# Edge attention: the two-part score product in two passes, with queries and key blocks rebuilt by SyncE's transfers

## The chip, the cores and the metric

The program runs on one NeuronCore of a Trainium2 chip. The time is device microseconds for one launch of the whole program. Engines are named as the profile names them: PE is TensorE's matmul, PEld its weight load, DVE is VectorE, ACT ScalarE, POOL GpSimd and SP SyncE. SP computes nothing; it only issues transfers.

## What is computed

The reference is a chain of two graph layers with a mixture of experts behind each. 64 graphs of 128 nodes with 128 features go through a convolution-and-gate layer, a routed feed-forward layer, an attention over the adjacency, and a second attention with a routed feed-forward layer. The change touches only the first attention (`edge_attention`). As the kernel evaluates it, for each graph b and each of its 8 heads h of 16 features:

```
x  = layernorm(x)                          # per node
q, k, v = x @ W_q, x @ W_k, x @ W_v        # 8 heads of 16
s  = (q_h . k_h) / sqrt(16) + adj * W_e[h] # 128 x 128 per head
s  = where(adj == 0, -1e30, s)
x += softmax(s) @ v_h  ->  @ W_o
```

## The kernel before

`edge_attention` works through 16 groups (`g`) of 4 graphs. A group has 8 units (`u`): graph `u // 2`, and half `u % 2` of its heads, so one unit is 4 heads of one graph, a PSUM bank of 128 x 512. Each engine runs its own written-out order, and semaphores join them.

**One unit on PE** is `score` (the mask as a bf16 product with the identity, then the score product), then `turn` (four transposes of the probabilities of two units earlier), then `weigh` (probabilities times values, three units earlier). Both `turn` and `weigh` are full f32, which the trace shows as twice the instructions for `weigh` (x8 for the x4 in the program). The score product is done to nearly f32 precision with operands split in a high and a low part (type fp32r): `mm3` is three passes of 512 columns, q_hi by k_hi, q_hi by k_lo and q_lo by k_hi (lines 116 to 118).

**Four heads in one product.** The stationary operand is `q` of one graph, all 128 rows (8 heads x 16 features). The moving operand is `k_blocks`: for each head a 128-row block that is zero except in the 16 rows of that head, so four heads side by side come out of one pass over 512 columns.

**Who builds the blocks.** ACT writes `k_hi` and DVE writes `k_lo` (both in `k_split`, one buffer). Then SP copies, head by head, 16 rows of `k_split` into the diagonal block: 8 transfers per group (`blocks`, line 1179), each of 16 rows x 2 parts x 512 elements. `k_blocks` has two buffers. The zeros around the diagonal are written once, ahead of the loop.

**The order around it.** While group g is scored, PE, ACT and DVE prepare group g+1 in fixed slots: the query projection behind unit 0, ACT's `q_head` and DVE's `front_q` (`q_lo`) at unit 1, the key projection behind unit 2, ACT's `k_head` and DVE's `front_k` (`k_lo`) at unit 3, values behind unit 4. SP, per group, issues `load` (the adjacency) and then `blocks`. PE's `score` of unit 0 of a group waits for all of the group's blocks (semaphore `kb`). DVE's `unit` adds the edge term for four heads (line 1420) and takes the maxima (line 1424). POOL gathers the rows of a later group (line 1506). In the first group DVE waits for such a gather.

## Time and profile before

| | |
|---|---|
| median of three runs | 2033.31 us (2028.76 to 2036.88) |
| the profiled execution | 2038.34 us, of which the span is 2035.9 us |
| PE busy | 1604.5 us, 79% of the span |
| the first attention | about 816 to 1202 us of the span |
| one of its groups | 22.49 us, of which PE is busy 21.97, DVE 20.07, ACT 16.99 |

The span runs from the first to the last instruction; 2.4 us lie around it. PE's busy time overstates its work a little, since the ends of matmuls are modelled; the distance from start to start is the better measure of what a matmul costs. In a timeline a row gives the start in us, the duration in us, the engine and line, the operation with its tiles and shapes, and in brackets how long the engine stood idle before it and what released it. A transfer's row on SPq is the time in which SP issues it, not the time in which the data moves.

### The profile page before, as it was taken

What the parts mean: (1) busy time and instruction counts of PE and PEld (TensorE: products, weight loads), DVE (VectorE), ACT (ScalarE), POOL (GpSimd) and SP (SyncE); (2) the same over time, 40 slices, a digit from 0 to 9 for tenths busy, and PEclk for the clock granted to TensorE, in tenths of its full rate; (3) what the DMA queues carried; (4) which work ended last, traced back from release to release, by engine and by line L of the source; (5) the groups of instructions that cost most, each with busy time, mean ns of one, the idle gap of its engine ahead of it and who ended that gap; (6) DMA issues with size and microseconds to landing.
All of it is one profiled execution on the core that took longest, in us unless ns stands there. A gap on an engine that the chain in (4) does not pass through costs nothing. (4 is left out here: it accounts for less than half of the span.)

```text
span 2035.9 us, 31194 instructions
## 1 busy us (share of the span) xinstructions
PE 1604.5 (79%) x9011; PEld 1313.3 (65%) x9011; DVE 1335.1 (66%) x3613; ACT 984.0 (48%) x2200; POOL 1080.3 (53%) x999
## 2 busy tenths in 40 slices
PE   5899999999158871599999967888877468888880
PEld 4677777777146660488888865666666457666760
DVE  3567767766356662588899855777777457665654
ACT  1332332332046660477777746666666245554550
POOL 1144553553444436766666115576777547776761
PEclk9899999999579995799999978888888579999995
DMA  7864654551056642333333201111111144344237
GB/s 202 246 149 119 152 142 111 147 149 52 21 170 199 190 149 46 54 57 64 57 58 54 47 13 32 32 45 53 42 44 50 39 170 148 127 131 133 94 107 247
DMA packets 140749, 210.82 MB, mean 104 GB/s; under 512 B 24342, under 2 KB 83482, under 8 KB 137574
## 3 DMA queue, kind: packets, MB, share of 16 engines
q1 hardware_dynamic: 91414, 110.92, 20.9%
q0 software_dynamic: 49088, 97.56, 17.2%
q10 hardware_dynamic: 144, 1.11, 0.2%
q8 instruction: 47, 0.77, 0.2%
q14 instruction: 56, 0.46, 0.1%
HBM read 126.62 MB, written 91.53 MB: 107 GB/s over the span
## 5 line engine op out<-in xcount | busy, mean ns | idle before, releaser
L1506 POOL DMA_INDIRECT x_sb<-results,slot_at x128 | 198.6, 1552 | 63.7 <-issue 31.3
L787 POOL DMA_INDIRECT rows<-g_row,g_slot_i x128 | 128.1, 1001 | 177.2 <-DVE g_slot_i L660 141.2
L1337 ACT ACTIVATE a_probs<-a_scores,a_top 128x128 f32<-128x128 f32 x512 | 163.8, 393 | 89.8 <-DVE a_top L1424 88.1
L2471 POOL DMA_INDIRECT halves<-f_yr,f_xr x156 | 163.3, 1047 | 81.4 <-issue 41.2
L1420 DVE SCALAR_TENSOR_TENSOR a_scores<-a_adj,a_w_edge,a_bank 128x128 f32<-128x128 f32 x512 | 143.0, 341 | 50.3 <-PE a_bank L118 33.2
L116 PE MATMUL f_bank<-f_xt_hi,f_wt 128*128 128x512 f32 x312 | 134.3, 431 | 46.7 <-DMA f_wt<-w_dram,f_w_at 46.4
L2148 POOL DMA_INDIRECT rows<-a_row,a_slot_i x128 | 125.0, 977 | 36.0 <-issue 30.1
L2379 DVE TENSOR_TENSOR f_work<-f_work,f_bank 128x512 f32<-128x512 f32 x117 | 80.5, 688 | 96.9 <-PE f_bank L118 96.9
L118 PE MATMUL f_bank<-f_xt_hi,f_wt 128*128 128x512 f32 x312 | 126.6, 406 | 0.0
L117 PE MATMUL f_bank<-f_xt_lo,f_wt 128*128 128x512 f32 x312 | 126.0, 404 | 0.0
L1250 PEld LDWEIGHTS a_bank<-a_v_ones,a_probsT 128*128 128x128 f32 x1024 | 124.6, 192 | 0.1
L1250 PE MATMUL a_bank<-a_v_ones,a_probsT 128*128 128x17 f32 x1024 | 123.8, 254 | 0.0
L116 PE MATMUL a_bank<-a_k_blocks,a_q_hi 128*128 128x512 f32 x192 | 119.3, 621 | 0.0
L116 PE MATMUL g_bank<-g_h_hi,g_conv_hi 128*128 128x512 f32 x272 | 118.9, 437 | 0.0
L2335 ACT ACTIVATE f_work<-f_bank 128x512 f32<-128x512 f32 x117 | 70.0, 599 | 90.3 <-PE f_bank L118 90.3
L118 PE MATMUL g_bank<-g_h_hi,g_conv_lo 128*128 128x512 f32 x272 | 113.0, 415 | 0.0
L117 PE MATMUL g_bank<-g_h_lo,g_conv_hi 128*128 128x512 f32 x272 | 112.7, 414 | 0.0
L2341 ACT ACTIVATE f_h_hi<-f_work 128x512 fp32r<-128x512 f32 x117 | 74.0, 632 | 65.0 <-DVE f_work L2379 65.0
L116 PE MATMUL a_bank<-a_xc_hi,a_proj_hi 128*128 128x512 f32 x96 | 52.0, 541 | 65.2 <-DVE a_rot_a L2027 35.4
L116 PEld LDWEIGHTS f_bank<-f_xt_hi,f_wt 128*128 128x128 f32 x312 | 61.3, 196 | 63.0 <-DMA f_wt<-w_dram,f_w_at 51.6
L2383 DVE TENSOR_TENSOR f_h_lo<-f_work,f_h_hi 128x512 fp32r<-128x512 f32 x117 | 81.6, 697 | 24.8 <-ACT f_h_hi L2341 18.1
L974 DVE TENSOR_TENSOR f_h_lo<-f_h,f_h_hi 128x512 fp32r<-128x512 f32 x78 | 53.5, 687 | 62.6 <-ACT f_h_hi L956 62.6
(391 smaller groups left out, 4964.9 us busy)
## 6 DMA issues: line engine op xcount, KB each, us to landing
rows<-vacant SPq DMA_DIRECT2D x128, 260.0 KB
results<-f_yr SPq DMA_DIRECT2D x39, 256.0 KB, 2.0
w_dram<-g_split SPq DMA_DIRECT2D x32, 288.0 KB, 2.5
a_k_blocks<-a_k_split SPq DMA_DIRECT2D x128, 64.0 KB
a_k_blocks<-a_k_split SPq DMA_DIRECT2D x64, 128.0 KB
f_work<-halves SPq DMA_DIRECT2D x16, 512.0 KB, 4.7
g_raw<-in_w SPq DMA_DIRECT2D x16, 288.0 KB, 3.6
w_dram<-g_split SPq DMA_DIRECT2D x8, 513.5 KB, 4.6
```

Of the source, the lines that this page charges most:

```text
L116: t.matmul(out, w_hi, x_hi, start=start, stop=False)
L117: t.matmul(out, w_hi, x_lo, start=False, stop=False)
L118: return t.matmul(out, w_lo, x_hi, start=False, stop=stop)
L787: p.indirect_dma_start(rows, bass.IndirectOffsetOnAxis(ap=slot_i[:, par, k, b:b + 1], axis=0), row[:, par, b, k, :], None).then_inc(sent[p ...
L1250: i = t.matmul(p_o[b // 2][:, o:o + HD + 1], probsT[:, u % 2, bass.ts(h, N)], v_ones[:, par, b, head * VH // H, :], start=True, stop=True)
L1337: i = a.activation(probs[:, u % 2, bass.ts(h, N)], src[:, bass.ts(h, N)], ACT.Exp, bias=top[:, u % 2, h:h + 1])
L1420: i = v.scalar_tensor_tensor(scores[:, u % 2, bass.ts(h, N)], adj[:, par, b, :], w_edge[:, head:head + 1], p_s[u % 2][:, bass.ts(h, N)], A ...
L1506: p.indirect_dma_start(x_sb[:, GB * g + b, :], None, io['results0'], bass.IndirectOffsetOnAxis(ap=c['slot_at'][:, at:at + 1], axis=0), com ...
L2148: p.indirect_dma_start(rows, bass.IndirectOffsetOnAxis(ap=slot_i[:, par, k, b:b + 1], axis=0), row[:, par, b, k, :], None).then_inc(sent[p ...
L2379: v.tensor_tensor(h[:, u % 4, :], act[:, u % 4, :], p_up[u % 2][:, :], ALU.mult).then_inc(sg["h"], 1)
L2383: v.tensor_tensor(h_lo[:, u % HR, :], h[:, u % 4, :], f(h_hi[:, u % HR, :]), ALU.subtract).then_inc(sg["h_lo"], 1)
L2471: p.indirect_dma_start(halves, bass.IndirectOffsetOnAxis(ap=tile_row(n, b, D + 1, D + 2).bitcast(U32), axis=0), yr[:, n % YR, b, :], None, ...
```

## The change

The query is stacked. `q_both` holds, for one half of the heads (64 rows of q), q_hi in rows 0 to 63 and q_lo in rows 64 to 127. `k_blocks` for that half holds each head's 16 rows twice, once for either side. One pass with the high part of k then gives q_hi by k_hi plus q_lo by k_hi, and a second pass with the low part gives q_hi by k_lo plus q_lo by k_lo: two passes in place of three, and one more small product than before. SP builds both: a new function `queries` issues four transfers per group (64 rows x 512 elements each), and `blocks` issues 16 in place of 8, of the same shape as before. `q_hi` and `q_lo` have one buffer each in place of two; `q_both` has two. PE's unit 0 waits for `qb` (the queries) and `kb`. In SP's order `queries` stands between `load` and `blocks`. A list of semaphores that this function doesn't use is dropped (33 fewer in all), so that fewer are cleared behind it.

```diff
-        q_hi, q_lo = (sb('q_hi', [128, 2, W], F32R), sb('q_lo', [128, 2, W], F32R))
+        q_hi, q_lo = (sb('q_hi', [128, W], F32R), sb('q_lo', [128, W], F32R))
+        q_both = sb('q_both', [128, 2, HALVES, W], F32R)
-        k_blocks = sb('k_blocks', [128, 2, 2, H, GB, N], F32R)
+        k_blocks = sb('k_blocks', [128, 2, 2, HALVES, 4, GB, N], F32R)
...
-        KB = 16 * H
+        KB = 2 * 16 * H
...
                 for h in range(H):
                     rows = slice(HD * h, HD * h + HD)
-                    s.dma_start(f(k_blocks[rows, par, :, h, :, :]), f(k_split[rows, :, :]).rearrange('p s (b n) -> p s b n', b=GB)).then_inc(sg['kb'], 16)
+                    half, j = divmod(h, 4)
+                    for side in range(2):
+                        at = slice(64 * side + HD * j, 64 * side + HD * j + HD)
+                        s.dma_start(f(k_blocks[at, par, :, half, j, :, :]),
+                                    f(k_split[rows, :, :]).rearrange('p s (b n) -> p s b n', b=GB)).then_inc(sg['kb'], 16)
+
+            def queries(g, par):
+                s.wait_ge(sg['q_hi'], g + 1)
+                s.wait_ge(sg['q_lo'], g + 1)
+                if reached(g, -U - 1, U):
+                    s.wait_ge(sg['s_out'], rise(g, -U - 1, U))
+                if has(g - 1):
+                    s.wait_ge(sg['qb'], rise(g - 1, 4 * 16 - 1, 4 * 16))
+                for half in range(2):
+                    for side, part in enumerate((q_hi, q_lo)):
+                        s.dma_start(f(q_both[64 * side:64 * side + 64, par, half, :]),
+                                    f(part[64 * half:64 * half + 64, :])).then_inc(sg['qb'], 16)
...
                     load(g + 1, 1 - par)
+                    queries(g + 1, 1 - par)
                     blocks(g + 1, 1 - par)
...
                 if u == 0:
-                    t.wait_ge(sg['q_hi'], g + 1)
-                    t.wait_ge(sg['q_lo'], g + 1)
+                    t.wait_ge(sg['qb'], rise(g, 4 * 16 - 1, 4 * 16))
                     t.wait_ge(sg['kb'], rise(g, KB - 1, KB))
...
-                mm3(t, four(out), q_hi[:, par, nodes], q_lo[:, par, nodes], k_blocks[:, par, 0, heads, b, :], k_blocks[:, par, 1, heads, b, :], start=False).then_inc(sg['s_out'], 1)
+                q = q_both[:, par, half, bass.ts(b, N)]
+                t.matmul(four(out), q, k_blocks[:, par, 0, half, :, b, :], start=False, stop=False)
+                t.matmul(four(out), q, k_blocks[:, par, 1, half, :, b, :], start=False, stop=True).then_inc(sg['s_out'], 1)
...
             def q_head(g, par):
-                if reached(g, -U - 1, U):
-                    a.wait_ge(sg['s_out'], rise(g, -U - 1, U))
+                if has(g - 1):
+                    a.wait_ge(sg['qb'], rise(g - 1, 4 * 16 - 1, 4 * 16))
```

SP's queue for one group, inside the loop, stands like this before (`a_adj` is the adjacency, the rows that say ISA are waits):

```order
L1164 ISA
L1165 ISA
L1165 DMA a_adj<-in_adj 128x4x128
L1168 REGISTER_ALU
L1176 ISA
L1179 DMA a_k_blocks<-a_k_split 16x2x512 x8
L1183 ISA
```

and like this with the change:

```order
L1160 ISA
L1161 ISA
L1161 DMA a_adj<-in_adj 128x4x128
L1182 REGISTER_ALU
L1187 ISA
L1190 DMA a_q_both<-a_q_hi 64x512
L1190 DMA a_q_both<-a_q_lo 64x512
L1190 DMA a_q_both<-a_q_hi 64x512
L1190 DMA a_q_both<-a_q_lo 64x512
L1172 ISA
L1178 DMA a_k_blocks<-a_k_split 16x2x512 x16
L1195 ISA
```

The four query transfers have come in between the adjacency and the blocks, behind a wait of their own, and the eight block transfers are sixteen of the same shape.

On PE, unit 0 of a group and the query projection behind it stand like this before:

```order
L1229 MATMUL a_bank<-a_masked,a_ident_bf 128x512
L116 MATMUL a_bank<-a_k_blocks,a_q_hi 128x512
L117 MATMUL a_bank<-a_k_blocks,a_q_hi 128x512
L118 MATMUL a_bank<-a_k_blocks,a_q_lo 128x512
L1237 MATMUL a_bank<-ident,a_probs 128x128 x4
L1250 MATMUL a_bank<-a_v_ones,a_probsT 128x17 x4
L116 MATMUL a_bank<-a_xc_hi,a_proj_hi 128x512
```

and like this with the change:

```order
L1242 MATMUL a_bank<-a_masked,a_ident_bf 128x512
L1244 MATMUL a_bank<-a_k_blocks,a_q_both 128x512
L1245 MATMUL a_bank<-a_k_blocks,a_q_both 128x512
L1251 MATMUL a_bank<-ident,a_probs 128x128 x4
L1264 MATMUL a_bank<-a_v_ones,a_probsT 128x17 x4
L116 MATMUL a_bank<-a_xc_hi,a_proj_hi 128x512
```

One pass of 512 columns is gone from each unit, and nothing else has moved on PE.

## Rows read from the trace of the kernel before

**Rows 1.** The page: TensorE's granted clock in 40 slices of the span, tenths of full speed.

```profile
PEclk9899999999579995799999978888888579999995
```

**Rows 2.** Busy times by window, one group: PE, PEld, DVE, ACT, POOL, clock, DMA, GB/s.

```profile
1016.33:1038.82 22.49, 21.97 (x160) 19.48 (x160) 20.07 (x63) 16.99 (x47) 14.98 (x11) 1.00 0.35 58
```

**Rows 3.** Timeline of PE: masks of units 0, 1, 5 (two passes with it) and next 0.

```profile
1016.33 0.38 PE L1229 MATMUL a_bank<-a_masked,a_ident_bf 128*128 128x512 bf16 x1
...
1019.64 0.39 PE L1229 MATMUL a_bank<-a_masked,a_ident_bf 128*128 128x512 bf16 x1
...
1030.97 0.38 PE L1229 MATMUL a_bank<-a_masked,a_ident_bf 128*128 128x512 bf16 x1
...
1031.42 0.40 PE L117 MATMUL a_bank<-a_k_blocks,a_q_hi 128*128 128x512 f32 x1
1031.65 0.39 PE L118 MATMUL a_bank<-a_k_blocks,a_q_lo 128*128 128x512 f32 x1
...
1038.82 0.38 PE L1229 MATMUL a_bank<-a_masked,a_ident_bf 128*128 128x512 bf16 x1
```

**Rows 4.** Timeline of DVE, the same group: unit 0, q_lo, k_lo, unit 5.

```profile
1018.26 1.11 DVE L1420 SCALAR_TENSOR_TENSOR a_scores<-a_adj,a_w_edge,a_bank 128x128 f32<-128x128 f32 x4
...
1023.70 0.68 DVE L1400 SCALAR_TENSOR_TENSOR a_q_lo<-a_bank,a_q_hi 128x512 fp32r<-128x512 f32 x1
...
1028.43 0.69 DVE L1404 TENSOR_TENSOR a_k_split<-a_bank,a_k_split 128x512 fp32r<-128x512 f32 x1
...
1032.08 1.12 DVE L1420 SCALAR_TENSOR_TENSOR a_scores<-a_adj,a_w_edge,a_bank 128x128 f32<-128x128 f32 x4 [1.21 <-PE a_bank L118]
```

**Rows 5.** Timeline of SP's queue: issue of blocks and adjacency, three groups.

```profile
816.28 5.13 SPq L1179 DMA_DIRECT2D a_k_blocks<-a_k_split  x8
...
850.69 6.25 SPq L1179 DMA_DIRECT2D a_k_blocks<-a_k_split  x8
...
1029.29 5.09 SPq L1179 DMA_DIRECT2D a_k_blocks<-a_k_split  x8
1039.08 0.39 SPq L1165 DMA_DIRECT2D a_adj<-in_adj  x1
```

**Rows 6.** By tile: issue of one block transfer, ns min/median/max; 64 KB, then 128 KB.

```profile
L1179 SPq DMA_DIRECT2D a_k_blocks<-a_k_split x128: 585/595/1482, 816.3 to 1167.5; - x128
L1632 SPq DMA_DIRECT2D a_k_blocks<-a_k_split x64: 585/597/1060, 1221.1 to 1562.4; - x64
```

**Rows 7.** Windows of 0.5 us behind the last block of 1029.29: last two numbers DMA share, GB/s.

```profile
1036.00:1036.50 0.50, 0.50 (x7) 0.50 (x6) 0.49 (x1) 0.00 (x0) 0.00 (x0) 1.00 0.84 101
1036.50:1037.00 0.50, 0.50 (x5) 0.46 (x5) 0.50 (x2) 0.27 (x1) 0.00 (x0) 1.00 0.00 0
```

**Rows 8.** Timeline, the stage's first unit: PEld's mask, and DVE's first scores.

```profile
823.95 0.15 PEld L1229 LDWEIGHTS a_bank<-a_masked,a_ident_bf 128*128 128x128 bf16 x1
...
840.05 1.12 DVE L1420 SCALAR_TENSOR_TENSOR a_scores<-a_adj,a_w_edge,a_bank 128x128 f32<-128x128 f32 x4 [16.85 <-DMA x_sb<-results,slot_at]
```

**Rows 9.** Timeline of the second attention: PE's stall in one of its groups.

```profile
1462.91 0.80 PE L116 MATMUL a_bank<-a_xc_hi,a_proj_hi 128*128 128x512 f32 x1 [3.21 <-DVE a_rot_a L2027]
```

**Rows 10.** Waits of 1290 to 1540, the same stall in all: us, times, longest.

```profile
PE a_bank L116 <- DVE a_rot_a L2027: 33.6, 11, 3.2
```

**Rows 11.** Windows around the stall of 1462.91: the number ahead of the last two is the clock.

```profile
1461.50:1462.00 0.50, 0.00 (x0) 0.00 (x0) 0.40 (x4) 0.00 (x0) 0.36 (x1) 0.74 0.00 0
...
1468.50:1469.00 0.50, 0.50 (x7) 0.50 (x5) 0.50 (x1) 0.00 (x0) 0.47 (x2) 0.93 0.00 0
```

**Rows 12.** Timeline of PE at half clock: one mask and the next.

```profile
841.17 0.65 PE L1229 MATMUL a_bank<-a_masked,a_ident_bf 128*128 128x512 bf16 x1
...
842.91 0.65 PE L1229 MATMUL a_bank<-a_masked,a_ident_bf 128*128 128x512 bf16 x1
```

**Rows 13.** Timeline of the stage's end: unit 0 of the last group, the last addition.

```profile
1172.62 0.38 PE L1229 MATMUL a_bank<-a_masked,a_ident_bf 128*128 128x512 bf16 x1
...
1201.03 0.69 DVE L1438 TENSOR_TENSOR x_sb<-x_sb,a_bank 128x512 f32<-128x512 f32 x1 [3.97 <-PE a_bank L1264]
```

More of the change, by code:

```diff
@@ L1095, in edge_attention @@
 def edge_attention(nc, io, x_sb, c):
-    pre = 'a0_'
+    pre = "a0_"
     H = 8
@@ L1131, in edge_attention @@
-        scores = sb('scores', [128, 2, W])
-        sg = {n: ctx.enter_context(nc.semaphore(pre + n)) for n in 'weights zeroed_v zeroed_p hi split input stats pairs squared mean_var rstd_step xn xT xc\n            xc_hi xc_lo proj proj_a proj_b rot q_hi q_lo k_hi k_lo kb v_out v masked s_out scores top exp\n            pT_out pT_a pv inv yn yT_out yT o_out added base shift r_small r_stats r_pairs r_squared r_mean_var r_rstd r_rows\n            r_xT r_xc r_logits_out r_logits r_rank r_hot r_mask r_mask_sum r_of_hot r_best r_below r_ex r_pos r_seen r_at_hot r_slot r_slot_i\n            r_total r_den r_inv r_gate r_twin'.split()}
+        proj_raw = sb("proj_raw", [128, NPROJ * D])
@@ new lines, in edge_attention @@
+        q_both = sb("q_both", [128, 2, HALVES, W], F32R)
+        k_split = sb("k_split", [128, 2, W], F32R)
+        k_hi, k_lo = (k_split[:, 0, :], k_split[:, 1, :])
+        k_blocks = sb("k_blocks", [128, 2, 2, HALVES, 4, GB, N], F32R)
+        v_ones = sb("v_ones", [128, 2, GB, VH, HD + 1])
+        top = sb("top", [128, 2, 4])
+        probs, probsT = (sb("probs", [128, 2, W]), sb("probsT", [128, 2, W]))
+        inv = sb("inv", [128, 2, 2 * H])
+        yn, yT = (sb("yn", [128, GB, D]), sb("yT", [128, W]))
@@ new lines, in edge_attention @@
+        w_edge = sb("w_edge", [128, H])
+        adj = sb("adj", [128, 2, GB, N])
+        masked = sb("masked", [128, 2, GB, N], BF16)
+        scores = sb("scores", [128, 2, W])
+        sg = {n: ctx.enter_context(nc.semaphore(pre + n)) for n in """weights zeroed_v zeroed_p hi split input stats pairs squared
+            mean_var rstd_step xn xT xc xc_hi xc_lo proj q_hi q_lo k_hi k_lo kb qb v_out v masked s_out scores top exp pT_out pT_a
+            pv inv yn yT_out yT o_out added""".split()}
@@ L1133, in edge_attention @@
         ctx.push(clear_behind(nc, sg))
         block = ctx.enter_context(nc.Block())
-        sent = [io['soft']['f1_sent0'], io['soft']['f1_sent1']]
-        fronts = {n: sg['r_' + n] for n in ('stats', 'pairs', 'squared', 'mean_var')}
-        RANK = 4
-        def parity(r, par, per):
-            return r * (per // 2) + (0 if par == 0 else -(per // 2))
-        first, both = ([io['soft'][f'a0_{n}{par}'] for par in range(2)] for n in ('first', 'both'))
-        loads = [(proj_raw, io['proj0']), (w_v, io['w_v0']), (w_o, io['w_o0'])]
@@ L1143, in edge_attention @@
-        loads += [(w_edge, io['w_edge'])]
+        first, both = ([io["soft"][f"a0_{n}{par}"] for par in range(2)] for n in ("first", "both"))
+        loads = [(proj_raw, io["proj0"]), (w_v, io["w_v0"]), (w_o, io["w_o0"])]
+        loads += [(w_edge, io["w_edge"])]
         RSTD = 2
         SCALE = float(np.float32(1.0 / np.sqrt(np.float32(HD))))
-        PE_PLAN = [[('front', 0)], [], [('front', 1)], [], [('front', 2), ('back', 0)], [], [('in', 0), ('back', 1)], []]
+        PE_PLAN = [[("front", 0)], [], [("front", 1)], [], [("front", 2), ("back", 0)], [], [("in", 0), ("back", 1)], []]
@@ new lines, in blocks @@
+                    for side in range(2):
+                        at = slice(64 * side + HD * j, 64 * side + HD * j + HD)
+                        s.dma_start(f(k_blocks[at, par, :, half, j, :, :]),
+                                    f(k_split[rows, :, :]).rearrange("p s (b n) -> p s b n", b=GB)).then_inc(sg["kb"], 16)
+            def queries(g, par):
+                s.wait_ge(sg["q_hi"], g + 1)
+                s.wait_ge(sg["q_lo"], g + 1)
+                if reached(g, -U - 1, U):
+                    s.wait_ge(sg["s_out"], rise(g, -U - 1, U))
+                if has(g - 1):
+                    s.wait_ge(sg["qb"], rise(g - 1, 4 * 16 - 1, 4 * 16))
+                for half in range(2):
+                    for side, part in enumerate((q_hi, q_lo)):
+                        s.dma_start(f(q_both[64 * side:64 * side + 64, par, half, :]),
+                                    f(part[64 * half:64 * half + 64, :])).then_inc(sg["qb"], 16)
```

235 lines of the change are left out of this document (114 added, 121 removed).

## The prediction

> **What bounds the kernel now.** I read the page first, then the busy times by window, then the timelines of PE, DVE and SP's queue over two groups of the first attention. The page only says where to look: in the slices of the first attention (the 17th to the 24th) TensorE's clock is at or near full speed, and behind them it is not [rows 1]. Taken over one group, PE is busy 21.97 of 22.49 us and DVE 20.07 [rows 2]. So the stage runs at PE's pace, with 22.49 us from unit 0 of one group to unit 0 of the next (1016.33 to 1038.82) [rows 3], and DVE is 2.4 us behind it as the next bound. One pass of 512 columns costs 0.23 us from start to start (1031.42 to 1031.65) [rows 3].
>
> The reader should then look at a queue that has no busy time at all in the page: SP's. The blocks of the next group can be issued only when k_lo is there. DVE ends k_lo at 1029.12 (1028.43 + 0.69) [rows 4], SP starts at 1029.29 and needs 5.09 us for eight transfers [rows 5], so it is done at 1034.38. DMA traffic behind them stops between 1036.0 and 1036.5 [rows 7], which puts the landing of the last one 1.6 to 2.1 us behind the end of its issue. PE wants the blocks at 1038.82 [rows 3]. The slack is 2.3 to 2.8 us per group. That is the number on which this change turns.
>
> **The change, part by part.**
>
> *PE, one pass less.* 8 units x 0.23 = 1.86 us per group, 128 x 0.23 = 29.8 us in the stage, if PE stays the bound. The two passes that remain are of the same shape (512 columns), so their price is the same. The stacking fills rows of the array and costs no time.
>
> *SP, four query transfers.* They wait for q_lo, which DVE ends at 1024.38, 4.7 us ahead of k_lo [rows 4]. The nearest price is that of a block transfer with twice the rows, 0.60 us [rows 6], so 4 x 0.64 = 2.6 us at the spacing found below. They fit into the gap ahead of k_lo and hide there. Without this cover they would add 2.6 us to each group. The low bound is the adjacency's 0.39 us each [rows 5], 1.6 us in all: nothing either.
>
> *SP, sixteen block transfers.* Each costs 0.595 us at the median [rows 6], and eight take 5.09 us, so (5.09 - 0.595) / 7 = 0.64 us from start to start. Sixteen take 15 x 0.64 + 0.6 = 10.2 us. From k_lo to the moment at which PE may start the next group: 0.17 us to the start of issue, 10.2 of issue, 2.0 of landing, 0.1 to wake, together 12.5 us. Until now PE came back to unit 0 just 9.70 us after k_lo (1038.82 - 1029.12), and with four passes less between them it would be 8.8 us. The blocks are **3.7 us late in every group**. The landing has a lower bound of 1.6 us and an upper one of 2.5 us (the stage's first unit, whose blocks were issued by 821.41, starts at 823.95 [rows 5, 8]); I take 2.0, inside what rows 7 show.
>
> Is it the number of transfers or their bytes that SP pays for? The row of 128 KB transfers stands at 597 ns and that of 64 KB at 595 [rows 6]: the same price for twice the bytes, so doubling the number doubles the time. [...]
>
> *What a group takes then.* Nothing hides the lateness: behind PE's unit 0 wait stand `turn` and `weigh` of the group before, so ACT and DVE run dry too. When PE starts at T, DVE starts unit 0 at T + 0.88 (now 1032.08 - 1030.97 = 1.11 from mask to scores, less one pass) [rows 3, 4]. From there to the end of k_lo DVE needs 10.86 us (1018.26 to 1029.12), nearly without a gap [rows 4]. So the period at full clock is 0.88 + 10.86 + 12.5 = 24.25 us, against 22.49. PE's saved passes are worth nothing on this chain but for the 0.23 us in its first term.
>
> *The clock.* The stall is longer than one that this trace already has. In the second attention PE stands still for up to 3.21 us in each group, 11 times [rows 9, 10]. [...] At half clock a unit's four passes take 1.74 us (841.17 to 842.91) [rows 12], so three take 1.30: DVE starts unit 0 about 0.6 us later, and unit 1's scores, behind unit 0's turn, weigh and projection at half speed (1016.33 to 1019.64 less 0.23, 3.1 us now [rows 3]; an estimated 5.3 then, as some of it is waiting), come at T + 6.2 where DVE would want them at T + 4.6. I add 1.65 us, with bounds of 1.0 (if the clock returns after 4.5 us) and 2.2. The period is then **25.9 us**.
>
> *The sum.* The first group's blocks are late too, but DVE stands until 840.05 for a gather [rows 8], 16 us longer than PE needs, which covers this (10.2 us of issue from 816.3 end at 826.5). For the second group SP starts at 850.69 and its eight transfers took 6.25 us, 1.1 more than the others [rows 5]; with 11.3 of issue and 2.1 behind it, group 1 starts at 864.1. Fourteen periods of 25.9 later, group 15 starts at 1226.7. Today it is 1172.62, and from there to the end of the last addition (1201.72) it is 29.1 us [rows 13]. There PE is the bound, so it gives 8 x 0.23 = 1.9 back and loses some 2.7 at half clock: 29.9. The stage ends at 1256.6, 54.9 us later. The 33 semaphores less to clear are taken at nothing: they are spread over three engines behind the stage, and if they save a few tenths it is far inside the bounds. Against the profiled execution: 2038.34 + 54.9 = 2093.2. The median of the runs is 5.0 us below it, so I predict **2088.2 us**.
>
> **The rivals.**
>
> *The clock holds.* Same lateness, but PE keeps full speed because DVE's pace thins its work evenly and the one gap is shorter than I think. Period 24.25: group 15 at 864.1 + 339.5 = 1203.6, end at 1203.6 + 29.1 - 1.9 = 1230.8, 29.1 later than now: 2062.4 us. For it: the stall rests on a landing time that I only bounded. Against it: 3.7 us is above every one of the 11 stalls at which the second attention loses its clock.
>
> *The transfers are hidden and PE's gain stands (the other sign).* This is so if the eight added blocks take under 2.3 to 2.8 us, less the 0.9 us by which PE comes sooner; that is, under 0.24 us each. Then the period falls by 1.86 us to 20.6, just above DVE's 20.07, and the whole gives 29.8: 2003.5 us. It would be so if data and not issue set the pace. [...] But 512 KB in 5.09 us is 103 GB/s [rows 5], with the DMA engines 0.35 busy [rows 2]: issue sets the pace, and nothing in the change touches it.
>
> *The two cancel.* With issue at 0.53 us each the lateness would eat the gain exactly (period 22.5). No row is that low: the minimum is 585 ns [rows 6].
>
> *It is worse than this.* Over ten us, SP's transfers meet POOL's gathers longer than now, and each may cost what it did at 850.69 (6.25 / 8 = 0.78 us) [rows 5]. Then issue takes 12.4 us, the period is 28.1, and 14 x 2.2 us come on top: 2118 us.
>
> **How the numbers follow.** Late blocks with a fallen clock 0.65 (its own range 2074 to 2104: 15 groups times 0.4 less or 0.5 more of landing, and 0.65 less or 0.55 more of clock), late blocks at full clock 0.22, hidden 0.05, cancelled 0.03, worse 0.05. The range 2058 to 2112 leaves out hidden, cancelled and worse, and a little of each tail. A measurement of this kernel can tell about 0.5% (10 us) from no change. Faster 0.05, same 0.03, slower 0.92.
>
> **What the profile after would show.** SP's queue: sixteen block transfers in about 10.2 us per group, four query transfers ended before k_lo. PE: one wait per group ahead of unit 0's mask, put down to a DMA of the blocks, of 3 to 4 us; two score passes per unit. The distance from one unit 0 to the next 25 to 27 us, with the clock near 0.8 over the stage; at 24.3 with clock 1.0 the first rival is right. DVE from its unit 0 to k_lo 10.9 us at full clock and about 12 with the clock fallen. If the issue spacing is below 0.55 us, or PE never waits for the blocks, I am wrong at the root.

## The result, and the profile of the changed kernel

The changed kernel takes 2140.68 us (median of 4 runs, 2129.57 to 2152.66) against 2034.25 us for the kernel before on the same chip: a ratio of **1.053, 95% interval 1.046 to 1.059**, slower by 106 us. The direction was forecast. The time, 2088.2 us, and its range, 2058 to 2112, were too low. The profiled executions took 2129.6 and 2038.3 us, so what the two traces show is 91 of the 106 us.

The page of the kernel after, the span and TensorE's granted clock in 40 slices:

```profile
span 2127.7 us, 31122 instructions
PEclk9999999998599975788878686898988669999995
```

Against [rows 1] the span is 91.8 us longer, and the slices that lie inside the first attention (the 17th to the 24th, as before) have fallen to 6, 7 and 8 tenths. The next stage's first instruction on DVE is at 1303.60. The last addition of this one ends at 1301.88, where it ended at 1201.72 [rows 13]:

```profile
1301.19 0.69 DVE L1452 TENSOR_TENSOR x_sb<-x_sb,a_bank 128x512 f32<-128x512 f32 x1 [3.97 <-PE a_bank L1278]
```

So 100.2 us are lost in this stage, and 8 us come back behind it. Those 8 us are not shown to be the change's. From the last addition to the end it is 834 us in the trace of before and 826 in that of after, but also 826 and 835 in two runs told below (b_kfirst, b_k12) that differ from the kernel before inside this stage alone. The look is therefore at its groups. SP's queue over one of them (start, issue time, tiles, count), which answers to [rows 5]:

```profile
904.37 0.52 SPq L1190 DMA_DIRECT2D a_q_both<-a_q_hi  x1
904.92 0.60 SPq L1190 DMA_DIRECT2D a_q_both<-a_q_lo  x1
905.57 0.61 SPq L1190 DMA_DIRECT2D a_q_both<-a_q_hi  x1
906.22 0.60 SPq L1190 DMA_DIRECT2D a_q_both<-a_q_lo  x1
913.14 10.37 SPq L1178 DMA_DIRECT2D a_k_blocks<-a_k_split  x16
923.93 0.39 SPq L1161 DMA_DIRECT2D a_adj<-in_adj  x1
```

By tile, ns of one issue (minimum, median, maximum), beside [rows 6]:

```profile
L1178 SPq DMA_DIRECT2D a_k_blocks<-a_k_split x256: 585/594/1762, 817.0 to 1262.9; - x128
L1190 SPq DMA_DIRECT2D a_q_both<-a_q_lo x32: 516/597/607, 814.6 to 1250.5; - x32
```

The queries are issued 6.3 us ahead of the blocks and are hidden. The sixteen block transfers take 10.4 us and begin when k_lo is there. DVE's rows of the same group, beside [rows 4], give that moment:

```profile
896.44 1.12 DVE L1434 SCALAR_TENSOR_TENSOR a_scores<-a_adj,a_w_edge,a_bank 128x128 f32<-128x128 f32 x4 [2.76 <-issue]
...
901.53 1.12 DVE L1434 SCALAR_TENSOR_TENSOR a_scores<-a_adj,a_w_edge,a_bank 128x128 f32<-128x128 f32 x4 [1.64 <-PE a_bank L1245]
...
910.33 1.12 DVE L1434 SCALAR_TENSOR_TENSOR a_scores<-a_adj,a_w_edge,a_bank 128x128 f32<-128x128 f32 x4 [2.06 <-PE a_bank L1245]
...
912.30 0.69 DVE L1418 TENSOR_TENSOR a_k_split<-a_bank,a_k_split 128x512 fp32r<-128x512 f32 x1
```

k_lo ends at 912.99. PE's masks at unit 0 of the groups 2, 3, 4 and 15 (each with the wait before it), beside [rows 3] and [rows 13]:

```profile
894.91 0.59 PE L1242 MATMUL a_bank<-a_masked,a_ident_bf 128*128 128x512 bf16 x1 [3.08 <-issue]
...
925.36 0.58 PE L1242 MATMUL a_bank<-a_masked,a_ident_bf 128*128 128x512 bf16 x1 [2.81 <-issue]
...
951.55 0.39 PE L1242 MATMUL a_bank<-a_masked,a_ident_bf 128*128 128x512 bf16 x1 [3.29 <-DMA a_k_blocks<-a_k_split]
...
1265.30 0.38 PE L1242 MATMUL a_bank<-a_masked,a_ident_bf 128*128 128x512 bf16 x1 [3.38 <-issue]
```

From k_lo to unit 0 it is 925.36 - 912.99 = 12.4 us. DVE's way from its unit 0 to k_lo, 10.86 us before, is 912.99 - 896.44 = 16.55 us, and the brackets say what it waits for: PE's scores (L1245), 1.6 and 2.1 us in these rows. Taken over 350 us of the stage (us, times, longest):

```profile
DVE a_scores L1434 <- PE a_bank L1245: 89.4, 63, 4.3
...
PE a_bank L1242 <- DMA a_k_blocks<-a_k_split: 31.8, 10, 4.5
```

Two of these groups as windows, busy times of PE, PEld, DVE, ACT, POOL, then the clock, beside [rows 2]:

```profile
894.91:925.36 30.45, 27.64 (x150) 24.10 (x151) 20.39 (x62) 17.21 (x46) 14.71 (x12) 0.72 0.47 79
925.36:951.55 26.19, 22.91 (x150) 20.09 (x151) 19.97 (x62) 17.10 (x46) 15.43 (x12) 0.88 0.52 90
```

The same instructions (150 of PE against 160 before) take 30.45 us in one group and 26.19 in the next, and the clock is what differs: a mean of 0.72 against 0.88. The windows of 0.5 us where the clock falls and where it comes back in the longer group, beside [rows 11] (the clock is the number ahead of the last two):

```profile
893.50:894.00 0.50, 0.00 (x0) 0.00 (x0) 0.18 (x1) 0.45 (x2) 0.50 (x1) 1.00 0.61 98
894.00:894.50 0.50, 0.00 (x0) 0.00 (x0) 0.00 (x0) 0.00 (x0) 0.35 (x2) 0.68 0.37 53
894.50:895.00 0.50, 0.09 (x2) 0.12 (x2) 0.00 (x0) 0.00 (x0) 0.50 (x1) 0.50 0.47 132
...
902.50:903.00 0.50, 0.50 (x4) 0.50 (x3) 0.47 (x2) 0.50 (x2) 0.30 (x1) 0.50 0.38 42
...
911.00:911.50 0.50, 0.50 (x6) 0.50 (x5) 0.47 (x3) 0.31 (x1) 0.00 (x0) 0.75 0.19 23
```

The clock falls to half speed (0.50) while PE stands still and stays there for 17.1 us (894.2 to 911.3), although PE's records fill every one of these windows from 895 on. The groups 1 to 15 have one such stretch each, 198 us in all: seven of 17 to 21 us, four of 10 to 14, four of 6.8. Eleven of them begin while PE waits; the other four (at 952.2, 1034.1, 1150.2 and 1266.2) begin 0.7 to 1.3 us after PE has resumed. The kernel before has none between 855 and 1195. In both kernels one more begins at the very end of the stage, 6 us (before) and 5 us (after) ahead of the last addition.

### The profile page after: what moved, and what is told of

Same layout as the page of the kernel before. It is cut to its first block and busy times, and to the rows that moved or that the text cites. A ratio compares the mean times of both kernels' runs of the same rounds, so it can differ in the third digit from the quotient of the medians.

```text
span 2127.7 us, 31122 instructions
## 1 busy us (share of the span) xinstructions
PE 1659.7 (78%) x8883; PEld 1358.9 (64%) x8883; DVE 1337.0 (63%) x3613; ACT 986.7 (46%) x2200; POOL 1082.1 (51%) x999
## 5 line engine op out<-in xcount | busy, mean ns | idle before, releaser
L116 PE MATMUL f_bank<-f_xt_hi,f_wt 128*128 128x512 f32 x312 | 133.5, 428 | 45.2 <-DMA f_wt<-w_dram,f_w_at 44.8
L1264 PEld LDWEIGHTS a_bank<-a_v_ones,a_probsT 128*128 128x128 f32 x1024 | 157.2, 234 | 0.1
L1264 PE MATMUL a_bank<-a_v_ones,a_probsT 128*128 128x17 f32 x1024 | 152.1, 284 | 0.0
L1358 ACT ACTIVATE a_probsT<-a_bank 128x512 f32<-128x512 f32 x128 | 75.3, 588 | 130.6 <-PE a_bank L1251 130.3
L1512 POOL TENSOR_TENSOR a_xc_lo<-a_xc,a_xc_hi 128x512 fp32r<-128x512 f32 x16 | 20.8, 1302 | 162.9 <-ACT a_xc_hi L1325 162.9
L1242 PE MATMUL a_bank<-a_masked,a_ident_bf 128*128 128x512 bf16 x128 | 60.4, 472 | 53.4 <-DMA a_k_blocks<-a_k_split 31.8
L1251 PE MATMUL a_bank<-ident,a_probs 128*128 128x128 f32 x512 | 97.2, 323 | 0.7 <-ACT a_probs L1351 0.7
```

Source lines behind the costliest of these rows:

```text
L116: t.matmul(out, w_hi, x_hi, start=start, stop=False)
L1251: i = t.transpose(p_t[u % 2][:, bass.ts(h, N)], probs[:, u % 2, bass.ts(h, N)], c["ident"][:, :])
L1264: i = t.matmul(p_o[b // 2][:, o:o + HD + 1], probsT[:, u % 2, bass.ts(h, N)], v_ones[:, par, b, head * VH // H, :], start=True, stop=True)
```

## The experiments

Two readings of the length stood against each other when the runs began, and the expectations call them by name. *Density*: the thinner TensorE's work is behind the stall (two passes in place of three), the longer the clock stays at half speed. *Phase*: what counts is at which moment of the group's pattern the stall falls, not how much work there is. Beside them stands the reading that all of the loss is one chain: late blocks, and the clock behind them.

### 1. The transfers without the passes, and the passes made up for

In the kernel before, eight more block transfers of the same shape into a scratch buffer, waited for as the others are (b_k16):

```diff
+                    s.dma_start(f(k_extra[rows, par, :, :, :]), f(k_split[rows, :, :])...).then_inc(sg["kb"], 16)
```

> The kernel before with its three passes and its direct queries, and eight more block transfers per group of the same shape, which write a scratch tile that nobody reads (the semaphore counts them, so PE waits for sixteen). Both theories: the blocks come late in every group, PE stands for about 3 us ahead of unit 0 and the clock falls. Theory 'density' (the clock stays low for long in the changed kernel because a unit has one pass of 512 columns less): here the clock is back 5 to 7 us after each stall, the period is about 26.2 us and the time about 2090 to 2095 us. Theory 'phase' (how long it stays low depends on when the stall comes, not on what PE does): low stretches of some 17 us in most groups as in the changed kernel, period about 28.6 us, time about 2140 us. If lateness is not the cause at all: 2034 us.

Measured: 2112.03 us, ratio 1.036 (1.031 to 1.041). The time lies between what the two readings gave. From group 5 on the periods are 27.2 to 27.4 us, all but the last; one of its groups as a window:

```profile
1081.58:1108.86 27.28, 25.05 (x159) 22.06 (x160) 20.22 (x62) 17.40 (x46) 14.96 (x11) 0.87 0.43 64
```

All three passes are still there and the loss is 76 us: late blocks alone slow the kernel. The low stretches are of 6.8 us there, and of 10.2 at most in the groups 1 to 14.

The changed kernel with the mask product twice in every unit, so that it has as many passes of 512 columns as before (a_dense):

```diff
                 t.matmul(four(out), ident_bf[:, :], mask..., start=True, stop=False)
+                t.matmul(four(out), ident_bf[:, :], mask..., start=False, stop=False)
```

> The changed kernel with the mask's product issued twice in each unit (the masked scores become -2e30 in place of -1e30, which changes nothing behind the softmax), so that PE streams as many columns per unit as before the change: more work, everything else equal. Theory 'density': the clock comes back sooner after each stall, the period falls to about 26 us and the kernel gets FASTER than the changed one by 30 to 45 us, to some 2095 to 2110 us. Theory 'phase': no faster, about 2140 to 2145 us.

Measured: 2101.39 us, 1.029 (1.024 to 1.035). With 128 more products it is 39 us *faster* than the changed kernel. The low stretches that begin between 855 and 1205 add up to 68 us where the changed kernel has 154, and none of them is over 10.2 us.

### 2. The stall filled, the transfers as late as before

Fourteen mask products stand ahead of PE's wait for the blocks at unit 0; each is overwritten by the unit's own (a_fill14):

```diff
-                if u == 0:
-                    t.wait_ge(sg["qb"], rise(g, 4 * 16 - 1, 4 * 16))
-                    t.wait_ge(sg["kb"], rise(g, KB - 1, KB))
-                    t.wait_ge(sg["masked"], g + 1)
...
+                if u == 0:
+                    t.wait_ge(sg["masked"], g + 1)
+                    for _ in range(14):
+                        t.matmul(four(out), ident_bf[:, :], mask..., start=True, stop=True)
+                    t.wait_ge(sg["qb"], rise(g, 4 * 16 - 1, 4 * 16))
+                    t.wait_ge(sg["kb"], rise(g, KB - 1, KB))
```

> The changed kernel with 14 extra mask products (3.0 us at full clock) that PE issues into unit 0's bank ahead of its wait for the blocks; unit 0's own mask product then overwrites them. The blocks are as late as before, but PE is not idle meanwhile. If the fallen clock costs what the late blocks don't: the clock stays at full speed, the period is the chain of DVE, issue and landing at full clock, 24.3 us, and the time about 2062 us. If the clock has little to do with it: 2140 us, and more where the filler overruns.

Measured: 2061.73 us, 1.012 (1.006 to 1.018). PE's timeline and the window of the group:

```profile
1006.95 3.18 PE L1241 MATMUL a_bank<-a_masked,a_ident_bf 128*128 128x512 bf16 x14
1010.49 0.39 PE L1244 MATMUL a_bank<-a_masked,a_ident_bf 128*128 128x512 bf16 x1 [0.36 <-DMA a_k_blocks<-a_k_split]
```

```profile
1010.49:1034.52 24.03, 23.26 (x164) 19.25 (x165) 20.06 (x62) 16.86 (x46) 15.04 (x12) 1.00 0.59 97
```

The blocks come no sooner, and PE still waits 0.36 us for them behind the filler (1.4 at most between 900 and 1160); but the wait is no longer one of 3 us, and the clock is 1.00 in this group and in the whole window from 871 to 1222. The period is 24.03 us. This is the decisive run: of the changed kernel's loss, 2140.7 - 2061.7 = **79 us are the clock**. The filler does two things at once, it fills the gap and it adds work. So the run prices the low clock; it does not show which of the two keeps the clock up. a_dense adds eight products to a group where this run adds fourteen, leaves the wait as it is, and still has 68 us of low clock between 855 and 1205, where this run has 6.8. Nor does every group of the changed kernel start at the low clock: each from 1 to 15 has its stretch, but four of them start at full clock (unit 0's mask takes 0.39 us at 951.55) and lose it just behind.

### 3. Half of the block transfers left out

Only one side of the blocks is built (a_k8). The product q_lo by k_hi, and with it q_lo by k_lo, is missing from the scores; the number and shape of PE's instructions are those of the changed kernel:

```diff
-        KB = 2 * 16 * H
+        KB = 16 * H
...
-                    for side in range(2):
+                    for side in range(1):
```

> The changed kernel with only the first side of the key blocks filled: eight block transfers per group in place of sixteen, the product of q_lo and k_hi is left out (rows 64 to 127 stay zero), the two passes are as in the changed kernel. Theory 'issue': the blocks are in time again, PE's gain of one pass per unit shows, the period is about 20.7 us and the time 2004 to 2012 us. Rival 'the stacked queries or the second bound eat it' (DVE busy 20.1 us a group, the four query transfers, the qb wait): 2025 to 2034 us.

Measured: 2021.34 us, 0.993 (0.990 to 0.996). One group as a window, and PE's waits in 350 us of the stage:

```profile
1001.67:1022.94 21.27, 20.23 (x151) 18.07 (x150) 19.97 (x63) 16.74 (x47) 15.11 (x12) 1.00 0.48 86
```

```profile
PE a_bank L116 <- POOL a_xc_lo L1512: 7.3, 12, 0.6
PE a_bank L116 <- DVE a_q_lo L1414: 4.3, 11, 0.4
```

Without the eight added transfers the change is a gain, though neither expectation gave its size. It is smaller than the passes: the period falls by 22.49 - 21.27 = 1.2 us and not by 1.86. PE now meets POOL's and DVE's operands for the projections 0.6 and 0.4 us too soon in each group, where in the kernel before these waits are of 0.2 and 0.3 us.

### 4. How much slack there was

Four more transfers in the kernel before (b_k12, whose edit is shown) put the slack to the test, twelve more (b_k20) the other end.

```diff
+                    if h < 4:
+                        s.dma_start(f(k_extra[rows, par, :, :, :]), f(k_split[rows, :, :])...).then_inc(sg["kb"], 16)
```

> The kernel before with four more block transfers per group (into a scratch tile) in place of eight more. They need 4 x 0.64 = 2.6 us, and the slack read from the trace of before was 2.3 to 2.8 us. If that slack is right, PE waits 0 to 0.5 us per group, the clock holds, and the time is 2034 to 2042 us. If the landing takes longer than I read (2.5 us or more), PE waits about 1 us: up to 2050 us. If the clock falls here too: 2080 us or more.

Measured: 2036.49 us, 1.002 (1.0005 to 1.0035). PE's wait for the blocks in 260 us of the stage:

```profile
PE a_bank L1232 <- DMA a_k_blocks<-a_k_split: 1.4, 2, 1.1
```

Four transfers are 2.6 us, and they use the slack up to within what PE notices, as the 2.3 to 2.8 us read from the trace of before said.

> The kernel before with twelve more block transfers per group (into scratch) in place of eight more: 2.6 us more of lateness than with sixteen, so that its period comes near that of the changed kernel's long ones, with PE's three passes. Theory 'density': low stretches stay at 6.8 to 10.2 us, period 29.9 us, time about 2150 us. Theory 'phase': at this period and with a stall of 5 to 6 us it too shows stretches of 13 us and more, period 31 to 33 us, time 2165 to 2195 us.

Measured: 2166.97 us, 1.066 (1.063 to 1.069), period 30.7 us. PE's gap is 4.9 us in most groups, and the low stretch is of 10.2 us in all from 2 to 14:

```profile
1083.00:1113.70 30.70, 25.78 (x158) 22.50 (x158) 20.19 (x62) 17.31 (x46) 14.98 (x12) 0.83 0.46 68
```

With three passes a gap of 4.9 us, longer than the changed kernel's usual 3, costs 10.2 us of low clock, not 17. The stretches of 13 us and more, which *phase* expected, did not come, but its time did (2165 to 2195 us): *density* gave about 2150. Why this run decides less between the two than it seems to is told below.

### 5. A thinner unit, and a later block

The changed kernel with the mask product left out of seven of the eight units (a_thin). The scores of those units are not masked:

```diff
-                t.matmul(four(out), ident_bf[:, :], mask..., start=True, stop=False)
+                if u == 0:
+                    t.matmul(four(out), ident_bf[:, :], mask..., start=True, stop=True)
```

> The changed kernel with the mask's product left out in seven of eight units (those scores are not masked), so that PE has one pass of 512 columns less per unit than the changed kernel: less work, all else equal. Theory 'density' (at half clock it is what a unit streams that decides how soon full speed comes back): the low stretches get longer still, 17 us and more in nearly every group, the period 30.5 us or more, and the kernel is no faster than the changed one, rather slower: 2140 to 2170 us. Theory 'phase': the same mix of stretches and a little less work, 2125 to 2138 us.

Measured: 2113.67 us, 1.038 (1.035 to 1.040): 27 us less than the changed kernel. Both expectations missed. At full clock the 112 products left out would take 112 x 0.23 = 26 us; whether the 27 us are theirs is not shown. The low clock lasts as long as in the changed kernel (201 us against 198), in thirteen pieces and not fifteen:

```profile
1116.50:1140.00 23.50, 23.04 (x91) 20.79 (x92) 12.61 (x39) 10.16 (x27) 13.40 (x10) 0.50 0.44 76
1171.00:1194.50 23.50, 22.97 (x90) 20.78 (x91) 12.63 (x39) 10.16 (x27) 12.97 (x10) 0.50 0.44 75
```

Here the clock stays at half speed (0.50) through both windows of 23.5 us, with PE busy for 23.0 of each. The stretches grow with the thinner unit; their sum and the time don't.

Two more transfers behind the changed kernel's sixteen (a_k18) move the stall by 1.3 us:

```diff
+                    if h < 2:
+                        s.dma_start(f(k_extra[rows, par, :, :, :]), f(k_split[rows, :, :])...).then_inc(sg["kb"], 16)
```

> The changed kernel with two more block transfers per group (into a scratch tile): 1.3 us more of lateness, which shifts its short periods of 26.1 us to about 27.3 us, the period at which the kernel before with sixteen transfers ran with low stretches of 6.8 us. Theory 'phase': it settles at 27.3 us with short stretches and gets faster than the changed kernel, some 2115 to 2125 us. Theory 'density': low stretches of 13 us and more stay, the period is about 29.9 us, time 2150 to 2165 us.

Measured: 2144.3 us (2 runs), 1.054 (1.051 to 1.058), 4 us over the changed kernel. Both expectations missed. The periods are 27.4 to 28.2 or 31.3 to 32.4 us, the stretches 6.8 to 17.1 (23.9 in the last group).

The changed kernel once more, unchanged (a_again), to see whether the mixture is its own:

> The changed kernel once more, for its trace. If the mix of short and long low stretches is a matter of chance, it differs from the first trace (four stretches of 6.8 us, eight of 13 us and more, one of them at the end); the time lies in 2129 to 2153 us.

Measured: 2143.62 us (one run). The periods are of the same two kinds (26.2 to 26.6, and 30.2 to 30.7 us, with one of 29.2), in another order, with nine stretches of 17.1 us and four of 6.8. Which of the two a group gets is not settled by the program alone.

### 6. The blocks in time with the change kept whole

If lateness and clock are all of the loss, sixteen transfers that start sooner must bring the gain. The projection of the keys is put ahead of that of the queries, and with it ACT's and DVE's evictions; SP issues the blocks and then the queries (a_kfirst):

```diff
-        ACT_Q, ACT_K, ACT_V, ACT_Y, ACT_IN = (1, 3, 5, 5, 7)
+        ACT_Q, ACT_K, ACT_V, ACT_Y, ACT_IN = (3, 1, 5, 5, 7)
...
-                    queries(g + 1, 1 - par)
                     blocks(g + 1, 1 - par)
+                    queries(g + 1, 1 - par)
...
-                w = n
+                w = 1 - n
```

> The changed kernel with the two projections exchanged: the key one stands behind unit 0 and the query one behind unit 2 on PE, ACT and DVE likewise, and SP issues the sixteen block transfers first and the four query transfers behind them. k_lo is there some 4.7 us sooner. Chain: 0.88 + 6.1 (unit 0 to k_lo) + 0.17 + 10.24 + 2.6 for the queries + 2.0 + 0.1 = 22.1 us a group, PE waits some 1.5 us, the clock holds: 2025 to 2035 us, a little better than before the change at best. If a wait of 1.5 us is enough for the clock to fall: 2070 us or more.

Measured: 2060.29 us, 1.012 (1.010 to 1.015), which is 80 us less than the changed kernel, still a loss, and in neither of the two ranges. PE's wait in 260 us of the stage is now for the last query transfer, and SP's queue shows why: the four queries stand behind the sixteen blocks.

```profile
PE a_bank L1242 <- DMA a_q_both<-a_q_lo: 17.5, 9, 3.2
```

```profile
1136.45 10.24 SPq L1178 DMA_DIRECT2D a_k_blocks<-a_k_split  x16
1146.89 0.51 SPq L1190 DMA_DIRECT2D a_q_both<-a_q_hi  x1
1147.44 0.60 SPq L1190 DMA_DIRECT2D a_q_both<-a_q_lo  x1
1148.08 0.60 SPq L1190 DMA_DIRECT2D a_q_both<-a_q_hi  x1
1148.72 0.60 SPq L1190 DMA_DIRECT2D a_q_both<-a_q_lo  x1
```

Next, the queries on ScalarE's queue: two behind unit 4 and one each behind units 5 and 6 (a_kfirst_act), or two behind unit 4 and two behind unit 5 (a_kfirst_act2).

```diff
+                    if has(g + 1):
+                        for n in {4: (0, 1), 5: (2, 3)}.get(u, ()):
+                            queries(g + 1, 1 - par, n)
```

> As the one with the key projection first, and the four query transfers are issued on ACT's queue (two behind unit 4, one each behind units 5 and 6) in place of SP's. The blocks are there after 0.88 + 6.1 + 0.17 + 10.24 + 2.1 = 19.5 us, below PE's 20.6 us, so nothing waits for SP; ACT has 17.0 us of work and 2.4 us of issuing, 19.4 of 20.6. PE's gain shows as in the run with one side of the blocks: period 21.2 us, time 2018 to 2025 us, faster than before the change by 0.5 to 0.8%. If ACT becomes the bound: 2030 to 2040 us.

> As the run with the key projection first and the queries on ACT's queue, but ACT issues two query transfers behind unit 4 and two behind unit 5 (none behind unit 6). In that run the last one was issued at 1019.48 and PE waited for it until 1022.44. Issued one unit sooner they land some 2.4 us sooner, PE waits for nothing, the clock stays up: period 21.3 to 21.6 us, time 2020 to 2028 us, faster than before the change by 0.3 to 0.7%. If the clock falls anyway, or ACT is the bound: 2035 to 2045 us.

Measured: 2040.22 us, 1.004 (1.002 to 1.007), and 2033.93 us, 1.001 (0.999 to 1.003). With the transfers on two queues it is 20 and 26 us less than with all on SP. But neither reaches what was expected, and both still have 51 us of low clock between 855 and 1205, behind waits of 1.2 to 2.4 us.

A third way to the same end moves DVE's statistics from unit 0 to unit 1, so that k_lo comes 1.9 us sooner (a_early with all transfers on SP, a_early_act with the queries on ScalarE's queue), with the kernel before and the same move as a control (b_stats):

```diff
-                        if u == 0:
+                        if u == 1:
                             front_stats(g + 2, par)
```

> The changed kernel with the key projection ahead of the query projection (all block and query transfers still on SyncE), and the front's statistics on VectorE moved from unit 0 to unit 1, behind the evictions of the keys, so that k_lo is ready about 1.9 us earlier in each group. The theory that late blocks and the clock that falls in the wait for them are the whole loss: the chain from k_lo through sixteen transfers to unit 0 is then near 20.3 us, under the 20.6 us of TensorE's own work, so a period of 21.2 to 21.5 us and 2018 to 2028 us. The rival, that the clock falls at waits near 1 us anyway: low-clock stretches as in the runs with the keys first, 2030 to 2050 us.

> As the kernel before it in this list, but the query transfers go on ScalarE's queue (two behind unit 4, two behind unit 5). The theory of late blocks: nothing is waited for, 2015 to 2025 us. The rival, that the clock falls at short waits or that something else of the thinner unit costs: 2028 to 2040 us, with the low-clock stretches that the same kernel without the moved statistics had (51 us in all).

> Control: the kernel before with the statistics moved from unit 0 to unit 1, nothing else. Both theories: 2034 us, give or take 5, since its blocks already came in time. If it is faster by more, the gain of the two kernels above is partly the move of the statistics.

Measured: 2058.01 us, 1.012 (1.009 to 1.015); 2045.43 us, 1.005 (1.003 to 1.007); control 2043.61 us, 1.005 (1.003 to 1.006). All three missed what was expected of them. The move is itself a loss of 8 us, so the two runs are no clean test of the theory. What it brings is a new wait (a_early, PE's waits in 260 us):

```profile
PE a_bank L1251 <- ACT a_probs L1351: 10.0, 11, 1.1
```

### 7. Short waits, filled

a_kfirst_act2 with five mask products (1.1 us) ahead of the waits, as in part 2 (a_act2_fill5), and with two (a_act2_fill2):

> The kernel with the keys first and the queries on ScalarE's queue (two behind unit 4, two behind unit 5), plus five more mask products (1.1 us of work) ahead of the waits for blocks and queries at unit 0 of each group. If short waits alone let the clock fall: no low-clock stretches left, 2022 to 2030 us although there is more work. If the clock falls for another reason: 2034 us or more, with stretches as before.

> As the kernel with the keys first, the queries on ScalarE's queue and five mask products ahead of the waits, but with two of them. TensorE's own work is 0.66 us per group shorter, 10 us in the stage. If the filler is paid by TensorE and two are enough to keep the clock: 2012 to 2020 us. If the clock falls again at the waits that are then longer by 0.66 us: 2024 to 2035 us, with low-clock stretches in the first attention.

Measured: **2023.92 us, 0.994 (0.992 to 0.996)**, and 2024.31 us, 0.995 (0.993 to 0.997). Neither has a low stretch between group 1 and the last group. A group of the first, and the second one's longest wait for the blocks (us, times, longest, in 260 us):

```profile
1037.13:1058.75 21.62, 21.31 (x156) 18.37 (x155) 20.25 (x63) 17.01 (x47) 14.98 (x11) 1.00 0.64 109
```

```profile
PE a_bank L1230 <- DMA a_k_blocks<-a_k_split: 7.7, 9, 1.3
```

With more work on PE than in a_kfirst_act2 the kernel is 10 us faster, so what the low clock behind the short waits cost there was more than the filler. Whether it helps because the wait is shorter or because PE streams more just ahead of it is not separated: no run has the same products at another place. Two products are enough. They are not 10 us better than five, as the last row shows: what PE doesn't spend on filler it waits for the blocks, 7.7 us in this part of the stage against 1.4 with five. So the second expectation's time came, without the low stretches that were its reason.

The order of the projections could itself be the gain. The kernel before with the keys first and nothing else (b_kfirst):

> Control: the kernel before (eight block transfers, three score passes) with the key projection ahead of the query projection, nothing else. If the gain of the filled kernel with the keys first comes from the change (one pass less on TensorE once the blocks come in time), this gives 2034 us, give or take 5, since TensorE bounds the stage and its work is the same. If the order of the projections itself were the gain, it would come out near 2022 us.

Measured: 2031.69 us, 0.999 (0.997 to 1.001). It isn't. Both filled versions beat the kernel before and the changed kernel, and every product of the change is in them.

## Why the time was missed, point by point

**What held.** PE bounds the stage before, and the slack of the blocks is 2.3 to 2.8 us (b_k12). SP pays for the number of transfers: 594 ns each, 10.4 us for sixteen, where 10.2 was forecast. Queries hidden: they are issued 6 us ahead of the blocks. From k_lo to unit 0 12.5 was forecast, 12.4 measured. Group 1 starts at 864.19, where 864.1 stood. PE waits once per group, for 2.7 to 3.4 us in most, where 3 to 4 were forecast (4.5 once, and 5.0 ahead of group 1). The period at full clock, 24.25, is the 24.03 of a_fill14, and the time for that case, 2062.4 us, is its 2061.7.

**The step that failed** is the one on the clock: "I add 1.65 us, with bounds of 1.0 (if the clock returns after 4.5 us) and 2.2." It took the time at half speed, 5.6 us behind the resumption at 1462.91, from the stall of the second attention [rows 11], another stage with other work behind its stall, and expected the same in each group here. No run shows a term of 1.65 us. What was measured per period is 28.65 us on average over fourteen ((1265.30 - 864.19) / 14), so the clock costs 28.65 - 24.25 = 4.4 us and not 1.65. The number borrowed was right for some groups: five periods are 26.0 to 26.6 us (25.9 forecast). But six are 30.2 to 30.7, all behind stretches of 17.1 us, and three lie between (28.3 to 29.5). Fourteen times 2.75 us are 38.5 us. The last group, with 20.5 us of low clock in it, took 36.6 us to the end of the stage where 29.9 was forecast: 6.7 more. Together that is 45.2 us, and the stage's end stood at 1256.6 in the forecast and at 1301.88 in the trace, 45.3 later. The 8 us that come back behind the stage stood at nothing in the forecast, so the profiled execution is only 36.4 us above its 2093.2.

**How a long stretch costs so much.** Between the stall and k_lo lies the whole way of four units. The forecast let PE fall behind DVE at unit 1 alone, since it let the clock return there. In the longer groups it does not return until unit 4, and DVE waits for PE at each unit between, so 10.86 us become 16.55. Over the groups 1 to 14 this way is of two kinds: 12.2 to 13.0 us behind stretches of 6.8 and 10.2 us (six groups; about 12 was forecast), 16.0 to 16.6 behind those of 13.7 and 17.1 (eight groups). And k_lo is what the next blocks, and so the next stall, hang on. That the clock's mean over these groups is 0.78, where the signs gave near 0.8, is no support for the step: the forecast's own period of 25.9 us with the borrowed stretch of 6.8 us in it makes 0.87.

**What the bound left out.** The range took the worst end of a term from the same row as the term. Its 2104 was made of 0.5 us more of landing and 0.55 us more of clock in each group, and 2112 left only a little beyond. The landing moved by a tenth; the term that had only a borrowed price had bounds as narrow as the measured one. The case called worse, 28.1 us per period and 2118 us, came near the measured period for a wrong reason, and its time is still 23 us short: but for one group (11.5 us for sixteen) no issue was slowed down (594 ns at the median, 10.2 to 10.7 us for sixteen).

**The other rivals.** "The clock holds" needed a gap too short for the clock to fall, and behind those of 2.7 us and more it fell in every group. "The two cancel" needed 0.53 us for each issue. "The transfers are hidden" needed 0.24 us for each; both fail on the 594 ns. What the last one would have brought a_k8 shows: 2021.3 and not 2003.5 us, since PE gets 1.2 of the 1.86 us.

**The sum as measured.** In medians: from 2140.7 to 2061.7 when the stall is filled (79 us, the clock), from there to 2024.3 when the blocks also come sooner and short waits are filled (37 us, the lateness), and that is 11 us under the kernel before in its own round, 2035.3 (what is left of the passes).

**What decides the length, and what stays open.** Why a group gets 6.8 or 17 us no run set out to settle by itself, but the traces answer it in part. Take the moment at which the clock falls, from the start of unit 0's mask (minus is ahead of it). In the two traces of the changed kernel and that of a_k18, the stretches of the groups 1 to 14 sort themselves by it, all 42 of them:

| the clock falls at | it stays low for | stretches |
|---|---|---|
| -3.3 to -2.0 us | 10.2 us | 6 |
| -1.7 to -0.47 us | 17.1 us | 21 |
| -0.46 to +0.7 us | 6.8 us | 12 |
| +1.0 to +1.3 us | 13.7 us | 3 |

The groups 9 and 3 of the changed kernel lie at the border. Their masks start at 1092.63 and 925.36 behind waits of 2.80 and 2.81 us. The clock falls 0.47 and 0.46 us ahead of them, and the stretches are of 17.1 and 6.8 us:

```profile
1092.00:1092.50 0.50, 0.00 (x0) 0.00 (x0) 0.00 (x0) 0.00 (x0) 0.35 (x2) 0.66 0.32 92
...
1109.00:1109.50 0.50, 0.50 (x5) 0.50 (x5) 0.47 (x2) 0.50 (x2) 0.00 (x0) 0.78 0.33 41
...
924.50:925.00 0.50, 0.00 (x0) 0.00 (x0) 0.00 (x0) 0.17 (x1) 0.41 (x1) 0.90 0.40 57
...
931.50:932.00 0.50, 0.50 (x5) 0.30 (x4) 0.06 (x1) 0.00 (x0) 0.50 (x2) 0.77 0.10 10
```

So in these kernels the *phase* orders the lengths, and the length of the wait does not. This is a sorting of traces, not a run that set the moment by itself. *Density* acts beside it: between +1.0 and +1.35 us, where the changed kernel has 13.7 us, b_k16 has 6.8 us ten times and 10.2 once, and a_dense (from its first mask product) 6.8 four times and 10.2 once. With one pass of 512 columns more in each unit no stretch of the groups 1 to 14 is over 10.2 us in either. b_k20 says less for it: its falls lie at -1.7 to -2.8 us, and part of that is where a_k18 has 10.2 us too. In a_thin two of the falls near -0.65 us bring 23.9 us, those of -0.4 to +0.2 us bring 6.8 as in the changed kernel, and the sum of low clock is no larger. The stall that the forecast borrowed loses its clock 1.2 us ahead of PE's return [rows 9, 11] and gets it back 6.8 us later, where the same moment here brings 17.1: neither number carries from one stage to another. Why the moments divide as they do is not shown.

## What to carry to other kernels

Before work is moved from TensorE to a queue of transfers, take the slack of that queue (last issue plus landing, against the moment of use) and divide it by 0.64 us per transfer: here it was room for four, and the change asked for eight. The stall that was new to a dense TensorE stage had two prices here, its own length and the clock behind it, and the second was the larger (79 of 116 us). It could not be taken from a stall in another stage (6.8 us of low clock there, up to 20.5 here), so let its bounds run from nothing to the whole stage at half speed. If such a wait can't be removed, try a few idle products ahead of it: fourteen gave back 79 us, and two turned a level result into a gain of half a per cent.

## What the runs showed of the hardware

The clock stayed at half speed (0.50) for 17.1 us (894.2 to 911.3 in the changed kernel), with PE's records filling every window from 895 on, and for 23.9 us in a_thin. PE at work without a gap in its records was no sign that the clock would be back soon.

In a_kfirst_act2 the clock fell behind waits far shorter than the 3 us of the changed kernel: one of 1.49 us ends at 1052.47, and the clock falls at 1054.5; one of 1.17 us ends at 1118.00, and it falls at 1119.4. But in the same trace a wait of 2.18 us, ended at 959.93, brought no fall. In a_kfirst the clock fell with PE at work, 1.2 us behind a wait of 2.14 us (ended at 1127.93), and came back 13.7 us later:

```profile
1129.00:1129.50 0.50, 0.50 (x7) 0.50 (x4) 0.50 (x3) 0.16 (x1) 0.50 (x1) 0.63 0.00 0
...
1130.00:1142.50 12.50, 12.50 (x45) 10.10 (x45) 7.44 (x26) 5.39 (x15) 10.40 (x8) 0.50 0.45 70
...
1142.50:1143.00 0.50, 0.50 (x6) 0.50 (x5) 0.50 (x3) 0.00 (x0) 0.21 (x1) 0.72 0.53 111
```

In a_act2_fill2 it held through waits of up to 1.3 us (1.00 from 865 to 1180), so length alone does not decide it either.

The issue of a transfer within SBUF took SP 594 ns at the median for 64 KB (`a_k_blocks`, L1178 of the changed kernel) and 597 ns for 128 KB (L1646); of the queries, 128 KB too, those from `a_q_hi` took 567 ns and those from `a_q_lo` 597.
